# Biases written into the accumulator's bank by ScalarE, in place of bias matmuls

## The chip, the cores and the metric

The kernel runs on one core of a Trainium2 chip. A core has five engines that run side by side and wait for each other by semaphores: PE (TensorE, matmuls into PSUM), DVE (VectorE), ACT (ScalarE), POOL (GpSimd) and SP, which issues most transfers. PSUM has eight banks, each one 128 x 512 f32 tile; PE writes there, ACT and DVE read and write there. The metric is the device time of one execution in microseconds (us), lower is better: 1836.86 us before, the median of 3 runs (1835.32 to 1838.39).

## The reference

x is 16 matrices of 512 x 512 ("layers" m or l below). Each goes through four stages, the fourth a recurrence over the layers:

```python
x = x + L0(x)                       # a Laplacian along both axes, and zR * y * (1 - y)
z = relu(x @ Wd[id] + bd[id])       # L1: a bottleneck of 128, weights picked by an id of the layer
y = x + z @ Wu[id] + bu[id]
x = x + layernorm(y) * g[id] + b[id]
x = x + L2(x)                       # the same form as L1, other weights
h = layernorm(gelu(x @ W1 + b1)) * g1 + be1          # L3: 512 -> 2048
phi = layernorm(h @ W2 + b2) * g2 + be2              # 2048 -> 512
s = (1 - a[l]) * s + a[l] * phi[l]
if (l + 1) % 4 == 0:
    s = layernorm(gelu(concat(s, ckpt) @ Wt + bt)) * gt + bet
x = x + s
```

## The kernel before

Products are taken in f16 with every operand split into a high and a low part, three matmuls for each product (high by high, high by low, low by high). A layer has four tiles of 128 rows. The first product of L3 (512 -> 2048) is cut into four blocks of 512 columns, so there are 16 x 4 x 4 = 256 blocks. The whole kernel is written as a row of **slots**, one for each block q: PE does `up_block(q)` (12 matmuls 128 x 512 into bank `hp[q % 2]`, and one more that adds the bias), then what table `SLOT` lists for the slot, then `down_block(q - 3)` (12 matmuls into `phi`). Slots -9 to -1 are the start, slots from 256 on the end. Sixteen slots are one layer of L3. The table spreads the work of the next layer's first stages ("front") over them: `D` is a bottleneck product down (12 matmuls, in slots 3 and 10 of 16), `U` a product up (3 matmuls and one for the bias, in slots 4 to 7 for L1 and 11 to 14 for L2), `T` a transposition through SP's queue, `XG` adds ln_b into the residual on POOL, `LP` and `L0` are the Laplacian on POOL and DVE, `CW` the split of the picked weights, `UA` and `UB` the split of the up product's bias. `MX` (25 matmuls) is the mixing with Wt, at every fourth layer. D, U and X (transposes on PE, layer 0 alone) share the banks `fp[0..3]`.

After `up_block(q)`, ACT takes gelu of the bank in place (L657), copies the high part (L649) and takes squares (L663); DVE makes the low part (`late<-hp,late`, "lo" below, `hidden`), SP transposes it, and `down_block(q)` runs three slots later. `up_block(q)` may start when lo of q - 2 is done (L1050). After a `U`, DVE runs `y<-fp,xr` (L832), bn_stats, bn_aggr, `y<-y,tiny,vec`, then, in the next slot, `normed`: `xr<-y,tiny,xr`, which waits for POOL's reciprocal root (`tiny<-tiny`, two instructions). Where layer data are transposed next, ACT (`turn`, `hl<-xr`) copies the high part and DVE the low part.

All engines run their lists in order; nothing is scheduled at run time. Within a slot g, DVE's order is: normed and bottleneck of slot g - 1, lo of block g - 1, turns of g, then the other events of g, then `adapted` (y and its statistics). ACT's is: turns of g, gelu and copies of block g, then the other events. POOL's is: XG, T, the L3 items (SA, PA, PB: statistics and the addition of s), the root for U, LP. SP's is: the transposition of block g - 1, T's of g, then loads.

## Time and profile before

| | |
|---|---|
| median of 3 runs | 1836.86 us (1835.32 to 1838.39) |
| the profiled execution | 1838.43 us, its span 1836.7 us |
| mean granted TensorE clock | 0.979 |
| busy share PE / DVE / ACT / POOL | 94% / 73% / 43% / 45% |
| bias matmuls, L1056 and L1118 | 256 and 128 |

A busy PE is not a PE at its peak, since matmuls overlap: one matmul of 512 columns is shown with 380 ns, but the next starts 0.216 us after it. How much PE could do is read from the distance of starts, and what it waits for from the idle time ahead of a group.

### The profile page before, as it was taken

The page shows a single profiled execution, that of the slowest core. Times are in us where ns is not written, and L with a number is a line of the kernel's source. Part 1 is how long each engine was busy: PE and PEld are TensorE (multiplying, and loading weights), DVE is VectorE, ACT ScalarE, POOL GpSimd, SP SyncE. Part 2 cuts the span into 40 slices and gives each one's busy share as a digit, 9 for nine tenths or more (in the row PEclk, how much of TensorE's full clock was granted, in tenths as well). Part 3 has the DMA queues.
Part 4 walks back from the last instruction along what each step waited for, and adds up shares of the span by engine and source line. Part 5 has one row for each costly group of instructions (what it writes and reads, how often), then busy time and mean ns, then how long its engine had stood idle before and what let it go on. Part 6 is the DMA issues. An engine that isn't in the chain of part 4 may idle for free.

```text
span 1836.7 us, 25635 instructions
## 1 busy us (share of the span) xinstructions
PE 1721.0 (94%) x7855; PEld 770.2 (42%) x7855; DVE 1340.9 (73%) x2037; ACT 793.5 (43%) x1782; POOL 820.5 (45%) x1068
## 2 busy tenths in 40 slices
PE   3768879999999999999999999999999999999997
PEld 2323334444444444444444444444444444444443
DVE  7877757788776877878776887778677787877433
ACT  4543333454444444444444444444444344444331
POOL 2462535455433545545344554535444453543112
PEclk9879889999999999999999999999999999999999
DMA  8145354655646565665647455575646446554422
GB/s 298 47 111 119 81 131 99 132 116 112 142 92 135 102 138 109 113 142 108 145 92 144 87 110 144 106 148 115 143 94 138 92 97 150 110 118 96 81 52 52
DMA packets 550753, 213.06 MB, mean 116 GB/s; under 512 B 503090, under 2 KB 519506, under 8 KB 547928
## 3 DMA queue, kind: packets, MB, share of 16 engines
q1 hardware_dynamic: 548064, 204.08, 52.5%
q10 hardware_dynamic: 2552, 7.34, 1.0%
q8 instruction: 63, 1.03, 0.2%
q14 instruction: 74, 0.61, 0.1%
HBM read 71.88 MB, written 16.78 MB: 48 GB/s over the span
## 4 chain that ended last, share of the span: by engine, by line
PE 45%; DVE 21%; POOL 12%; issue 10%; DMA 5%; SPq 4%; ACT 2%; DVEq 0%; POOLq 0%; ACTq 0%
PE phi L1068 17%; PE hp L1054 17%; DVE late L799 4%; POOL tiny L524 4%; PE fp L1138 4%; PE fp L1032 3%; DMA late<-late 3%; DVE tiny L834 3%; POOL lh L524 3%; DVE y L799 3%; DVE xr L799 2%; POOL x L524 2%; POOL la L524 2%; DVE hl L799 2%; PE fp L1120 2%
## 5 line engine op out<-in xcount | busy, mean ns | idle before, releaser
L1054 PE MATMUL hp<-w1s,x3t 128*128 128x512 f16 x3072 | 709.4, 381 | 29.0 <-DVE late L799 28.8
L1068 PE MATMUL phi<-w2s,late 128*128 128x512 f16 x3072 | 709.4, 381 | 7.4 <-DVE w2s L799 7.4
L524 POOL TENSOR_TENSOR tiny<-tiny 128x1 f32<-128x1 f32 x544 | 264.2, 486 | 769.9 <-DVE tiny L803 536.6
L1054 PEld LDWEIGHTS hp<-w1s,x3t 128*128 128x128 f16 x3072 | 299.2, 98 | 401.5 <-DVE late L799 39.2
L1068 PEld LDWEIGHTS phi<-w2s,late 128*128 128x128 f16 x3072 | 301.6, 98 | 374.7 <-issue 16.0
L657 ACT ACTIVATE hp<-hp 128x512 f32<-128x512 f32 x256 | 148.7, 581 | 385.4 <-PE hp L1056 384.0
L799 DVE SCALAR_TENSOR_TENSOR late<-hp,late 128x512 f16<-128x512 f32 x256 | 174.6, 682 | 71.0 <-ACT late L663 70.7
L799 DVE SCALAR_TENSOR_TENSOR xr<-y,tiny,xr 128x512 f32<-128x512 f32 x128 | 176.2, 1377 | 65.5 <-POOL tiny L524 65.5
L649 ACT ACTIVATE hl<-xr 128x512 f16<-128x512 f32 x120 | 75.5, 629 | 327.0 <-DVE xr L799 314.2
L649 ACT ACTIVATE late<-hp 128x512 f16<-128x512 f32 x256 | 153.0, 598 | 64.3 <-DMA late<-late 56.7
L663 ACT ACTIVATE late<-hp 128x512 f16<-128x512 f32 x256 | 151.4, 591 | 0.0
L524 POOL TENSOR_TENSOR xr<-xr,late 128x512 f32<-128x512 f32 x52 | 66.5, 1278 | 154.9 <-DVE late L799 154.9
L799 DVE SCALAR_TENSOR_TENSOR la<-x,coef,la 128x512 f32<-128x512 f32 x64 | 53.1, 830 | 107.1 <-POOL la L524 106.9
L799 DVE SCALAR_TENSOR_TENSOR y<-fp,xr 128x512 f32<-128x512 f32 x128 | 87.6, 684 | 50.9 <-PE fp L1120 50.9
L1032 PE MATMUL fp<-ft,ws 128*128 128x512 f16 (+1 forms) x396 | 89.7, 382 | 23.2 <-DMA ft<-hl 11.1
L524 POOL TENSOR_TENSOR lh<-xin 128x510 f32<-128x510 f32 x120 | 109.4, 931 | 0.0
L1120 PE MATMUL fp<-ws,zs 128*128 128x512 f16 x372 | 101.9, 383 | 0.0
L524 POOL TENSOR_TENSOR xr<-x,vec 128x512 f32<-128x512 f32 x64 | 86.9, 1358 | 33.4 <-DMA vec<-in_L_cond_ln_b 20.6
L799 DVE SCALAR_TENSOR_TENSOR hl<-xr,hl 128x512 f16<-128x512 f32 x120 | 89.6, 747 | 14.3 <-ACT hl L649 7.2
L799 DVE SCALAR_TENSOR_TENSOR y<-y,tiny,vec 128x512 f32<-128x512 f32 x124 | 96.0, 774 | 4.6 <-DVE tiny L803 0.2
L1056 PE MATMUL hp<-b1r,ones 128*128 128x512 f16 x256 | 97.1, 379 | 0.0
L834 DVE BATCH_NORM_STATS2 tiny<-y 128x6 f32<-128x512 f32 x128 | 88.9, 695 | 4.4
(133 smaller groups left out, 1687.7 us busy)
## 6 DMA issues: line engine op xcount, KB each, us to landing
xin<-in_x SPq DMA_DIRECT2D x16, 1024.0 KB
out<-xr SPq DMA_DIRECT2D x48, 256.0 KB, 2.9
wraw<-in_L_cond_W SPq DMA_DIRECT2D x32, 256.0 KB, 3.1
xin<-in_x SPq DMA_DIRECT2D x32, 252.0 KB
wraw<-in_L_cond_down_w SPq DMA_DIRECT2D x16, 256.0 KB, 2.8
wraw<-in_L_cond_up_w SPq DMA_DIRECT2D x16, 256.0 KB, 3.5
vec<-in_L_cond_ln_g SPq DMA_DIRECT2D x16, 256.0 KB, 3.9
vec<-in_L_cond_ln_b SPq DMA_DIRECT2D x16, 256.0 KB, 4.5
```

The costliest lines, as they stand in the source:

```text
L524: pool.tensor_tensor(out_, a, b, op).then_inc(done, 1)
L649: act.activation(out_, in_, ACT.Copy, scale=scale).then_inc(done, 1)
L657: act.activation(h, h, ACT.Gelu, scale=1.0 / WS, accum_out=hst[:, n % 2, 0, fc:fc + 1])\
L663: act.activation(hs[:, b, 1], h, ACT.Square, accum_out=hst[:, n % 2, 1, fc:fc + 1]).then_inc(sq_done, 1)
L799: dve.scalar_tensor_tensor(out_, a, sc, b, op0, op1).then_inc(done, 1)
L834: dve.bn_stats(bn, y[:, :]).then_inc(bnf_done, 1)
L1032: last = pe.matmul(out_, lhs(u, a), rhs(v, b), start=(q == 0 and t == 0), stop=(q == n - 1 and t == 2))
L1054: pe.matmul(h, x3t[:, u, k, j * P:(j + 1) * P], w1s[:, v, k, cols], start=(k == 0 and u == 0 and v == 0), stop=False)
L1056: pe.matmul(h, ones[:, 0], b1r[:, cols], start=False, stop=True).then_inc(w1_done, 1)
L1068: last = pe.matmul(phi[:, n % 2], ht[:, q % 4, u, k], w2s[:, v, NT * fc + k], start=(fc == 0 and k == 0 and t == 0), stop=(fc == FB - 1 an ...
L1120: last = pe.matmul(bank, zs[:, u, j * P:(j + 1) * P], ws_of(w)[:, v, 1], start=False, stop=(u == 1))
L1138: last = pe.matmul(fp[:, 3], left, wts[:, v, NT * h + k], start=False, stop=(h == 0 and k == NT - 1 and t == 2))
```

## The change

From slot 32, 33, 38 or 43 on (by q % 4), the bias matmul of `up_block(q)` goes: b1 is loaded once as 128 equal rows (`BL`), and ACT copies it, times 256, into the bank before the products accumulate onto it (`seed`). For the up products of layers 2 to 15 the same is done by `US`, from a 128-row load of up_b (256 KB in place of 4 KB and 4 KB) from which POOL subtracts ln_b (`UD`); `UA` and `UB` go for these. 221 + 112 = 333 bias matmuls go. `hp` has three banks (block q waits for lo of q - 3), `fp` three (MX has one of them, so D and U of layers from 1 on take turns in two). DVE makes lo first in a slot, ahead of normed. `XG` from the second of four tiles on waits for the y of the tile before. LP and L0 are spread more evenly, their buffer lh is single from layer 2 on, the load of layer 3's x comes in slot 20 in place of 17, the load and split of Wt in slots 34 to 50 in place of 9 to 15, and the last eight of 16 centrings of W2 go from ACT and POOL (`CG`, `CP`) to DVE (`CE`).

```diff
+SEEDED = (32, 33, 38, 43)
+SEEDED_UP = 2
+
+
+def is_seeded(q):
+    return q >= SEEDED[q % FB]
...
+def place_bias(at, c, w):
+    if w < 2 * SEEDED_UP:
+        at(c, ("UA", w))
+        at(c + 1, ("UB", w))
+    else:
+        at(c, ("UD", w))
...
-    at(2, ("UA", 2 * m))
-    at(3, ("UB", 2 * m), ("D", 0, m, None), ("XG", 0, m, 0), ("LR", 2 * m + 1))
+    place_bias(at, 2, 2 * m)
+    at(3, ("D", 0, m, None), ("XG", 0, m, 0), ("LR", 2 * m + 1))
     for j in range(NT):
+        if m >= SEEDED_UP:
+            at(3 + j, ("US", 0, m, j))
...
-        at(5 if m == 2 else 1, ("LX", m))
-    for r, c in enumerate({1: (16, 17, 18, 19), 2: (14, 15, 16, 17)}.get(m, (7, 8, 14, 15))):
+        at({2: 5, 3: 4}.get(m, 1), ("LX", m))
+    for r, c in enumerate({1: (16, 17, 18, 19), 2: (11, 13, 15, 17), 3: (8, 10, 12, 14)}.get(m, (5, 8, 11, 14))):
         at(c, ("LP", m, r))
-        at(c + 1, ("L0", m, r))
+        at(c + 1 + (m > 2), ("L0", m, r))
...
-    2: [("XG", 1, 0, 2), ("XL", 1, 2), ("U", 0, 0, 3), ("D", 1, 0, 2), ("LH", 0)] + chunks("CE", 0, 4)
-       + chunks("CG", 8, 12) + chunks("CP", 8, 12),
-    3: [("X", 1, 3), ("LO", 0), ("U", 1, 0, 2), ("LH", 1)] + chunks("CE", 4, 8) + chunks("CG", 12, 16)
-       + chunks("CP", 12, 16),
-    4: [("XG", 1, 0, 3), ("XL", 1, 3), ("X", 2, 2), ("LO", 1), ("D", 1, 0, 3), ("LH", 2)],
-    5: [("XL", 2, 2), ("LO", 2), ("U", 1, 0, 3), ("LH", 3), ("SI",)],
+    2: [("XG", 1, 0, 2), ("XL", 1, 2), ("U", 0, 0, 3), ("D", 1, 0, 2), ("LH", 0)] + chunks("CE", 0, 4),
+    3: [("X", 1, 3), ("LO", 0), ("U", 1, 0, 2), ("LH", 1)] + chunks("CE", 4, 8),
+    4: [("XG", 1, 0, 3), ("XL", 1, 3), ("X", 2, 2), ("LO", 1), ("D", 1, 0, 3), ("LH", 2)] + chunks("CE", 8, 12),
+    5: [("XL", 2, 2), ("LO", 2), ("U", 1, 0, 3), ("LH", 3), ("SI",)] + chunks("CE", 12, 16),
...
-for _c, _event in {9: ("WTL", 0), 11: ("WT", 0), 12: ("WTL", 1), 15: ("WT", 1), 16: ("B2L",), 18: ("B2",)}.items():
+for _c, _event in {34: ("WTL", 0), 40: ("WT", 0), 41: ("WX", 0), 42: ("WTL", 1), 49: ("WT", 1), 50: ("WX", 1),
+                   51: ("B2L",), 54: ("B2",), 55: ("BX",),
+                   22: ("BL", 0), 23: ("BL", 1), 31: ("BL", 2), 37: ("BL", 3)}.items():
...
-    BANK[_e] = _i % (4 if _e[0] == "X" or _e[2] == 0 else 3)
+    BANK[_e] = min(range(3 if _e[0] == "X" or _e[2] == 0 else 2), key=lambda b: _turn[b])
+    _turn[BANK[_e]] = _i
...
-        hp = ctx.enter_context(nc.psum_tensor("hp", [P, 2, D], F32))
-        fp = ctx.enter_context(nc.psum_tensor("fp", [P, 4, D], F32))
+        hp = ctx.enter_context(nc.psum_tensor("hp", [P, 3, D], F32))
+        fp = ctx.enter_context(nc.psum_tensor("fp", [P, 3, D], F32))
...
-                wait(sp, ubl_done, w)
                 if w >= 2:
                     sp.wait_ge(relu_done, down_of(w % 2, w // 2 - 1, NT - 1))
-                for n, t in enumerate((up_b[w % 2], ln_b[w % 2])):
-                    sp.dma_start(ubr[2 * n:2 * n + 2], t[bass.ds(i, 1)].to_broadcast([2, D])).then_inc(ubr_ld, 16)
+                wait(sp, ubl_done, min(w, 2 * SEEDED_UP))
+                if w < 2 * SEEDED_UP:
+                    for n, t in enumerate((up_b[w % 2], ln_b[w % 2])):
+                        sp.dma_start(ubr[2 * n:2 * n + 2], t[bass.ds(i, 1)].to_broadcast([2, D])).then_inc(ubr_ld, 16)
+                else:
+                    wait(sp, us_done, (w - 2 * SEEDED_UP) * NT)
+                    sp.dma_start(ub[:, :], up_b[w % 2][bass.ds(i, 1)].to_broadcast([P, D])).then_inc(ubr_ld, 16)
...
-                if e[0] == "CP":
-                    w = w2_raw[e[1]]
-                    pool.wait_ge(s_gw, e[1] - 2 * NT + 1)
-                    pool.wait_ge(s_cs, 3)
-                    tt(w, w, mean, ALU.subtract, s_cep)
...
+                    if m > 0 and j > 0:
+                        pool.wait_ge(yf_done, UP[y_, m, j - 1] + 1)
...
+                if e[0] == "UD":
+                    w = e[1]
+                    pool.wait_ge(ubr_ld, ubr_loads(w))
+                    wait_vec(pool, w)
+                    tt(ub[:, :], ub[:, :], vec[:, 1], ALU.subtract, ud_done)
...
-                wait(pool, l0x, i - 1)
-                c = xin[:, r + 1]
-                tt(lh[:, b, 1:D - 1], c[:, 0:D - 2], c[:, 2:D], ALU.add, l0h)
-                tt(lh[:, b, 0:D:D - 1], c[:, 1:D - 1:D - 3], c[:, 1:D - 1:D - 3], ALU.add, l0h)
+                wait(pool, l0x, i - (m < 2))
...
+            def seed(q):
+
+                act.wait_ge(lo_done, q - 2)
+                k = q % FB
+                act.wait_ge(bias_ld[k], 16)
+                bank = hp[:, q % 3]
+                if k == 3:
+                    bank = bank.rearrange("p (h n) -> p h n", h=2)
+                copy(bank, b1t[k], seed_done, scale=WS)
...
+                if e[0] == "US":
+                    _, y_, m, j = e
+                    act.wait_ge(ud_done, 2 * m + y_ - 2 * SEEDED_UP + 1)
+                    last = LAST_IN["U", y_, m, j]
+                    count, of = {"D": (zlo_done, DOWN), "U": (yf_done, UP)}[last[0]]
+                    act.wait_ge(count, of[last[1:]] + 1)
+                    copy(fp[:, BANK["U", y_, m, j]], ub[:, :], us_done, scale=WS)
...
+                if 0 <= g + 1 < NQ and is_seeded(g + 1):
+                    seed(g + 1)
...
+                if 0 <= g - 1 < NQ:
+                    hidden(g - 1)
                 for e in SLOT.get(g - 1, ()):
                     normed(e)
                 for e in SLOT.get(g - 1, ()):
                     bottleneck(e)
-                if 0 <= g - 1 < NQ:
-                    hidden(g - 1)
...
-                wait(pe, lo_done, q - 1)
-                cols, h = slice(fc * D, (fc + 1) * D), hp[:, q % 2]
+                wait(pe, lo_done, q - 2)
+                cols, h = slice(fc * D, (fc + 1) * D), hp[:, q % 3]
+                if is_seeded(q):
+                    pe.wait_ge(seed_done, seeds_of(q))
+                else:
+                    pe.matmul(h, ones[:, 0], b1r[:, cols], start=True, stop=False)
                 for k in range(NT):
                     for u, v in ((0, 0), (0, 1), (1, 0)):
-                        pe.matmul(h, x3t[:, u, k, j * P:(j + 1) * P], w1s[:, v, k, cols],
-                                  start=(k == 0 and u == 0 and v == 0), stop=False)
-                pe.matmul(h, ones[:, 0], b1r[:, cols], start=False, stop=True).then_inc(w1_done, 1)
+                        last = pe.matmul(h, x3t[:, u, k, j * P:(j + 1) * P], w1s[:, v, k, cols],
+                                         start=False, stop=(k == NT - 1 and u == 1),
+                                         skip_group_check=is_seeded(q))
+                last.then_inc(w1_done, 1)
...
-                    pe.wait_ge(ubl_done, w + 1)
-                    bank = take(e)
-                    pe.matmul(bank, ones[:, 1], ubs_of(w)[:, :], start=True, stop=False)
+                    if m >= SEEDED_UP:
+                        pe.wait_ge(us_done, SEED[y_, m, j] + 1)
+                        bank = fp[:, BANK[e]]
+                    else:
+                        pe.wait_ge(ubl_done, w + 1)
+                        bank = take(e)
+                        pe.matmul(bank, ones[:, 1], ubs_of(w), start=True, stop=False)
```

PE, from the `D` of slot 91 on: `hp<-w1s` is the first product, `phi<-w2s` the second, L1118 (`ubs`) and L1056 (`b1r`) the bias matmuls. Before:

```order
L1032 MATMUL fp<-ft,ws 128x512 x12
L1068 MATMUL phi<-w2s,late 128x512 x12
L1054 MATMUL hp<-w1s,x3t 128x512 x12
L1056 MATMUL hp<-b1r,ones 128x512
L1118 MATMUL fp<-ubs,ones 128x512
L1120 MATMUL fp<-ws,zs 128x512 x3
L1068 MATMUL phi<-w2s,late 128x512 x12
L1054 MATMUL hp<-w1s,x3t 128x512 x12
```

and after:

```order
L1107 MATMUL fp<-ft,ws 128x512 x12
L1148 MATMUL phi<-w2s,late 128x512 x12
L1133 MATMUL hp<-w1s,x3t 128x512 x12
L1204 MATMUL fp<-ws,zs 128x512 x3
L1148 MATMUL phi<-w2s,late 128x512 x12
L1133 MATMUL hp<-w1s,x3t 128x512 x12
```

Both bias rows are gone; the rest stands as it stood.

DVE, from the y of slot 91 (layer 6 of L2, first tile) to the y of slot 92; `late<-hp,late` is lo, `xr<-y,tiny,xr` is normed, `hl<-xr,hl` a turn's low part, the last row but one PB. Before:

```order
L799 SCALAR_TENSOR_TENSOR y<-fp,xr 128x512
L834 BN_STATS tiny<-y 128x6
L803 BN_AGGR tiny<-tiny 128x2
L799 SCALAR_TENSOR_TENSOR y<-y,tiny,vec 128x512
L799 SCALAR_TENSOR_TENSOR xr<-y,tiny,xr 128x512
L799 SCALAR_TENSOR_TENSOR late<-hp,late 128x512
L799 SCALAR_TENSOR_TENSOR hl<-xr,hl 128x512
L799 SCALAR_TENSOR_TENSOR late<-late,tiny 128x512
L799 SCALAR_TENSOR_TENSOR y<-fp,xr 128x512
```

and after:

```order
L874 SCALAR_TENSOR_TENSOR y<-fp,xr 128x512
L909 BN_STATS tiny<-y 128x6
L878 BN_AGGR tiny<-tiny 128x2
L874 SCALAR_TENSOR_TENSOR y<-y,tiny,vec 128x512
L874 SCALAR_TENSOR_TENSOR late<-hp,late 128x512
L874 SCALAR_TENSOR_TENSOR xr<-y,tiny,xr 128x512
L874 SCALAR_TENSOR_TENSOR hl<-xr,hl 128x512
L874 SCALAR_TENSOR_TENSOR late<-late,tiny 128x512
L874 SCALAR_TENSOR_TENSOR y<-fp,xr 128x512
```

lo has moved ahead of normed, so that nothing stands any more between normed and the turn that reads its result.

ACT, in slots 92 and 93 (`hl<-` turns, `hp,tiny<-hp` gelu, `late<-hp` and `late,tiny<-hp` copy and squares). Before:

```order
L649 ACTIVATE hl<-xr 128x512
L657 ACTIVATE hp,tiny<-hp 128x512
L649 ACTIVATE late<-hp 128x512
L663 ACTIVATE late,tiny<-hp 128x512
L649 ACTIVATE hl<-x 128x512
L657 ACTIVATE hp,tiny<-hp 128x512
L649 ACTIVATE late<-hp 128x512
L663 ACTIVATE late,tiny<-hp 128x512
```

and after (`fp<-ub` is US, `hp<-b1c` and `hp<-brows` are seeds of two blocks, from buffers that hold b1):

```order
L712 ACTIVATE hp<-b1c 128x512
L712 ACTIVATE hl<-xr 128x512
L720 ACTIVATE hp,tiny<-hp 128x512
L712 ACTIVATE late<-hp 128x512
L726 ACTIVATE late,tiny<-hp 128x512
L712 ACTIVATE fp<-ub 128x512
L712 ACTIVATE hp<-brows 128x512
L712 ACTIVATE hl<-x 128x512
L720 ACTIVATE hp,tiny<-hp 128x512
L712 ACTIVATE late<-hp 128x512
L726 ACTIVATE late,tiny<-hp 128x512
```

A seed of the next block stands ahead of each turn and gelu, a US behind the squares.

## Rows read from the trace of the kernel before

**Rows 1.** The page: busy us (share of the span) and instructions of each engine.

```profile
PE 1721.0 (94%) x7855; PEld 770.2 (42%) x7855; DVE 1340.9 (73%) x2037; ACT 793.5 (43%) x1782; POOL 820.5 (45%) x1068
```

**Rows 2.** Stretches of 16 slots: us, then busy PE, PEld, DVE, ACT, POOL, clock, DMA.

```profile
211.00:339.70 128.70, 105.73 (x462) 45.78 (x461) 89.92 (x133) 48.95 (x111) 62.21 (x74) 0.92 0.47 103
339.70:444.00 104.30, 100.73 (x458) 44.61 (x457) 81.47 (x125) 46.81 (x108) 51.75 (x66) 0.98 0.61 124
...
665.50:765.80 100.30, 98.75 (x458) 44.47 (x457) 77.39 (x120) 46.05 (x106) 50.84 (x64) 1.00 0.58 124
...
1402.00:1511.20 109.20, 109.20 (x507) 49.51 (x506) 81.03 (x128) 49.18 (x112) 50.25 (x67) 1.00 0.56 118
```

**Rows 3.** Groups by line and shape: busy us, mean ns, idle before.

```profile
L799 DVE SCALAR_TENSOR_TENSOR xr<-y,tiny,xr 128x512 f32<-128x512 f32 x128 | 176.2, 1377 | 65.5 <-POOL tiny L524 65.5
...
L1056 PE MATMUL hp<-b1r,ones 128*128 128x512 f16 x256 | 97.1, 379 | 0.0
...
L1118 PE MATMUL fp<-ubs,ones 128*128 128x512 f16 x124 | 47.6, 384 | 3.8 <-DVE zs L799 3.7
...
L799 DVE SCALAR_TENSOR_TENSOR ubs<-ubr,tiny,ubs 4x512 f16<-4x512 f32 x31 | 31.7, 1021 | 0.1
...
L649 ACT ACTIVATE late<-xr 128x512 f32<-128x512 f32 x16 | 10.0, 625 | 0.0
...
L799 DVE SCALAR_TENSOR_TENSOR late<-late,bg,rows 128x512 f32<-128x512 f32 x8 | 8.7, 1141 | 0.0
```

**Rows 4.** Timeline of PE in slot 72: start us, us, instruction.

```profile
613.66 2.75 PE L1054 MATMUL hp<-w1s,x3t 128*128 128x512 f16 x12
...
616.25 0.38 PE L1056 MATMUL hp<-b1r,ones 128*128 128x512 f16 x1
616.47 2.75 PE L1068 MATMUL phi<-w2s,late 128*128 128x512 f16 x12
```

**Rows 5.** Waits over the whole span: us in total, times, longest us.

```profile
DVE xr L799 <- POOL tiny L524: 65.5, 128, 0.9
...
PE hp L1054 <- DVE late L799: 28.8, 20, 4.4
```

**Rows 6.** Timeline of PE, slots 12 to 20.

```profile
182.43 4.83 PE L1032 MATMUL fp<-ft,ws 128*128 128x512 f16 x12 [8.85 <-DVE ws L799]
...
219.31 5.16 PE L1054 MATMUL hp<-w1s,x3t 128*128 128x512 f16 x12 [4.43 <-DVE late L799]
...
256.12 5.28 PE L1032 MATMUL fp<-ft,ws 128*128 128x512 f16 x12 [11.08 <-DMA ft<-hl]
```

**Rows 7.** Timeline of DVE, slot 12.

```profile
178.15 2.29 DVE L799 SCALAR_TENSOR_TENSOR wts<-late,wts 128x2048 f16<-128x2048 f32 x1 [7.66 <-ACT wts L649]
```

**Rows 8.** Timeline of SP, slot 19.

```profile
240.77 2.44 SPq L384 DMA_DIRECT2D xin<-in_x  x7
```

**Rows 9.** Timeline of DVE, slots 92 to 94.

```profile
744.22 0.68 DVE L799 SCALAR_TENSOR_TENSOR y<-fp,xr 128x512 f32<-128x512 f32 x1
...
747.24 1.68 DVE L799 SCALAR_TENSOR_TENSOR xr<-y,tiny,xr 128x512 f32<-128x512 f32 x1 [0.51 <-POOL tiny L524]
748.84 0.68 DVE L799 SCALAR_TENSOR_TENSOR late<-hp,late 128x512 f16<-128x512 f32 x1
...
754.09 0.75 DVE L799 SCALAR_TENSOR_TENSOR xr<-y,tiny,xr 128x512 f32<-128x512 f32 x1 [0.51 <-POOL tiny L524]
```

**Rows 10.** Timeline of POOL, the same slots.

```profile
744.38 1.28 POOL L524 TENSOR_TENSOR xr<-xr,late 128x512 f32<-128x512 f32 x1 [2.68 <-DVE late L799]
745.99 1.14 POOL L524 TENSOR_TENSOR tiny<-tiny 128x1 f32<-128x1 f32 x2 [0.34 <-DVE tiny L803]
747.11 1.26 POOL L524 TENSOR_TENSOR xr<-xr,vec 128x512 f32<-128x512 f32 x1
```

**Rows 11.** Timeline of ACT, slot 92.

```profile
742.28 0.63 ACT L649 ACTIVATE hl<-xr 128x512 f16<-128x512 f32 x1 [4.62 <-DVE xr L799]
```

104 lines of the change are left out of this document (65 added, 39 removed).

## The prediction

> **What bounds the kernel now.** I read the page's busy shares first, then the windows by 16 slots, then the timeline of PE, then the waits. PE is shown busy for 94% of the span [rows 1], but that line can't tell waiting from pipelining, so the distance of starts decides. In slot 72 the 12 matmuls of the first product start at 613.66 and the bias matmul at 616.25: 2.59 us, 0.216 each; the bias matmul holds PE until 616.47, 0.22 more [rows 4]. A stretch without mixing has 16 x 25 matmuls of the blocks, 24 of D and 8 x 4 of U, 456 in all, 98.5 us at that pace; it takes 104.3 from 339.7 on and 100.3 from 665.5 on. One with mixing has 506, 109.2 us, and from 1402.0 takes just that [rows 2]. So from slot 32 (339.7 us) on PE runs at its pace with a few us of waiting per stretch. From there to the end 6751 matmuls stand, 1457 us, in 1497 us of span: 40 us of waits and tail. Ahead of it PE is not the bound: slots 16 to 31 need 99 us and take 128.7, at a granted clock of 0.92, partly the lower level, 1.2 GHz, after long waits [rows 2].
>
> **The PE part.** 221 bias matmuls of first products and 112 of up products go, each worth the 0.216 us by which it delays the next start, though the profile shows 0.379 and 0.384 us for one [rows 3, 4]: 333 x 0.216 = 71.9 us. All lie from slot 20 on, nearly all where PE is saturated. A bias matmul ahead of a wait of PE gives nothing; the wait of a first product for lo comes 20 times [rows 5], so at most 4 us are lost. Bounds: 68 and 72; I take 72.
>
> **What ACT takes over.** 333 copies of 128 x 512 f32. No row shows one from SBUF into PSUM; the nearest, SBUF to SBUF, takes 625 ns [rows 3]. That is 208 us on top of 793.5 [rows 1], 55% of the span. ACT is nowhere near the bound, so throughput costs nothing. The order may: a seed waits for lo of q - 3 and stands behind ACT's work of slot q - 2, a turn that waits for normed included. In slot 92 that turn came after 4.62 us of waiting [rows 11]. UB's DVE part leaves: 28 of 31 at 1.02 us, 29 us [rows 3]. POOL gets 28 subtractions, some 1.26 us like the one at 747.11 [rows 10], 35 us on an engine at 45% [rows 1].
>
> **The third hp bank.** PE waits 28.8 us for lo [rows 5]. With the bank a first product may come one slot later behind DVE, 5 to 6 us; for an unseeded block that covers every one of these waits, whose longest is 4.4. For a seeded block part is taken back: the seed stands behind normed of slot q - 3's U, a turn (0.63), gelu and copies (about 2) and itself (0.6). What is left over today's gate I put at 2 to 3 us.
>
> **The start.** Three waits go by name. In slot 12 the D of layer 1 waits 8.85 us for the split of its weights and then runs 4.83 us in place of 2.75, the first half at the lower clock [rows 6]; DVE stood 7.66 us behind ACT's copy of Wt and worked 2.3 on it [rows 7]. Wt moves to slots 40 to 50, where DVE gets 4.6 us in slots without a U. What is late next is the load of the down bias, a few us less late, so 9 of the 11 us come back. In slot 20 the D of layer 2 waits 11.08 us for a transposition and runs 5.28 us [rows 6]. SP is in order: the load of layer 3's x stands in slot 17 but waits for a Laplacian that DVE makes in slot 18, and goes out at 240.77 [rows 8], with the transpositions of slots 17 to 19 queued behind it. In slot 20 that load no longer blocks anything; 13.6 us at stake, 11 taken. In slot 17 the first product waits 4.43 us for lo and runs 5.16 [rows 6], 6.8 us, which the third bank covers with some 3 us of smaller waits of this kind up to slot 31. Eight centrings move to DVE in slots 4 and 5, at 1.14 us each 9 us [rows 3], while POOL and ACT lose theirs; bounds +9 (DVE delays the transposes of layer 0) and -5 (its waits for a POOL that was centring); I take +2. Two fp banks in place of three ask only for the y or the D two turns back, a slot old; nothing. Sum: -9 - 11 - 10 + 2 = -28, and I allow -15 to -43.
>
> **DVE in the runs of four U.** Here something is paid back. Three changes meet between two y. (a) The XG addition of POOL no longer lies beside normed: normed takes 1.68 us beside POOL's addition at 747.11 and 0.75 without one [rows 9, 10]. The mean of 1377 ns over 128 [rows 3] says that 86 were slowed by 0.93; I expect half of these to be rid of it, since LP now starts behind the root in slots 5, 11 and 14: -40 us of DVE in all. (b) lo no longer stands between normed and the turn, so DVE waits for ACT's copy, 0.63 us [rows 11] and two handovers, 0.75 us, 8 times a stretch; in exchange lo covers the 0.51 us of waiting for the root [rows 5, 9]. (c) XG now waits for y and POOL does it first in the slot, then the addition of s or a root of L3, then the root for U. In slots 4, 5, 11, 12 and 13 both stand ahead: from the end of y 1.26, 1.28 and 1.14 us [rows 10] make 3.8 us, against 2.4 that DVE has to do; 1.4 us of wait, 5 times.
>
> Per stretch without mixing: UB -2, (a) -3, (b) +6 - 4, (c) +7: +4 us, against 22.9 us in which DVE is idle today (100.3 - 77.4) [rows 2]. Over the stretch DVE stays below PE, which needs 93.3 (432 x 0.216). Within a run it doesn't: from the first y to the fourth I count 23 to 25 us, with a Laplacian pair in slots 7 and 13, where PE now needs 3 x 27 x 0.216 = 17.5. The lag of 6 to 8 us stands against about 5 of leeway. So PE waits some 0 to 5 us per stretch, where it waited 2 to 6. Between the ends, no wait left in slots 32 to 255 (-25) and twice today's (+30), I take +8.
>
> A rule of the Trainium skill speaks against (a): "SBUF — State Buffer", section Who interferes with whom, has a DVE instruction with two SBUF inputs contend with a POOL one that reads SBUF, whoever issues first keeping the shared ports to its end. The rows on normed agree with it. By it `y<-y,tiny,vec`, which has two such inputs and now lies beside XG's end, inherits up to 0.4 us, 84 times, 34 us of DVE instead of none; an estimate by that rule alone would put a third of it, some 10 us, on top of the sum.
>
> **Sum.** 1838.43 (the profiled execution) - 72 - 28 + 8 = 1746; the median of the runs lies 1.6 lower, so 1745.
>
> **The rivals.**
> 1. *DVE becomes the bound in the runs of four.* For it: its work in a run exceeds PE's new time. Against: 22.9 us of idle time a stretch to catch up. If PE waits 7 to 8 us a stretch, +55 over 14 in place of +8, the start gives 15 to 28: 1785 to 1800 at worst, 1775 as its centre.
> 2. *PE doesn't wait at all after slot 32.* The third bank and the even Laplacian hold the lag; the start gives all 43: 1838 - 72 - 25 - 43 - 2 = 1696; I give its centre as 1705.
> 3. *Slower: the root chain on POOL.* XG's new wait puts POOL one addition behind every y, and in-order normed, turn, gelu and seed hang on it. Were (b) and (c) with nothing hidden, 8 x 0.75 + 5 x 1.4 = 13 us a stretch, 14 stretches, 182 us: 1838 - 72 - 28 + 182 = 1920. It decides from 100 / 14 = 7.1 us per stretch that reach PE; 22.9 us of idle DVE speak against it.
> 4. *The change does not do what it says for time*: removed matmuls stood where PE waits anyway for ACT or DVE. Then only the start gains: 1810. Rows of a stretch at exactly PE's pace exclude most of that.
>
> **How the numbers follow.** Forecast (1725 to 1765) 0.53; rival 1 0.20; rival 2 0.20; rival 3 0.03; rival 4 0.04. The range for 8 in 10 takes most of rivals 1 and 2: 1708 to 1785. 0.2% of the time, 3.7 us, is about what a measurement of this kernel can tell from no change. Faster by more: 0.95; within: 0.02; slower by more: 0.03.
>
> **What will show it.** In the windows a stretch without mixing should take 93 to 98 us (432 matmuls) and one with mixing about 104 (482); if they stand near 101, rival 1 is right, and the waits should then name the seed (a PE first product that waits for ACT) rather than lo. The wait of DVE's normed for POOL's root should grow in number of us (65.5 today) and its mean fall from 1377 ns to about 1050. The D of slots 12 and 20 should follow their first product at once. ACT's busy time should be near 1000 us, seeds at 0.6 us. The forecast is wrong if slots 0 to 31 don't shrink by 15 to 43 us, or if the matmul starts are no longer 0.216 us apart.

## The result, and the profile after

The changed kernel takes 1822.49 us (median, 1819.69 to 1827.68), the kernel before in the same comparison 1837.05: ratio 0.9923, interval 0.9907 to 0.9939. That is 14.6 us faster, where 92 were forecast. The profiled execution has a span of 1818.1 us, 1836.7 before, 18.6 less; the sums below are of these two spans.

The page of the changed kernel, busy us (share of the span) and instructions, beside [rows 1]:

```profile
PE 1664.0 (92%) x7522; PEld 739.9 (41%) x7522; DVE 1294.1 (71%) x2017; ACT 933.5 (51%) x2079; POOL 854.6 (47%) x1087
```

The 333 matmuls are gone (7855 to 7522), and PE is busy for a smaller share. So it waits more. Where, the same windows of about 16 slots show as in [rows 2] (us, then busy PE, PEld, DVE, ACT, POOL, clock, DMA):

```profile
193.20:304.60 111.40, 100.42 (x452) 44.55 (x451) 80.71 (x124) 50.65 (x116) 59.73 (x72) 0.95 0.60 125
...
530.30:636.70 106.40, 104.32 (x483) 47.00 (x482) 76.69 (x121) 56.94 (x129) 51.10 (x65) 1.00 0.54 122
636.70:741.40 104.70, 97.36 (x433) 42.73 (x432) 75.77 (x121) 57.57 (x131) 54.38 (x68) 0.97 0.59 126
...
1598.80:1693.80 95.00, 93.31 (x433) 42.14 (x432) 68.39 (x117) 55.14 (x129) 39.12 (x55) 1.00 0.59 118
```

Slots 16 to 31 take 111.4 us in place of 128.7, and slot 32 begins 32.5 us earlier (first products at 304.6, before at 337.1). But a stretch without mixing (the third row), which has 24 matmuls less than before, takes 104.7 us in place of 100.3; at 0.216 us its 432 matmuls need 93.3. One with mixing (the second row) takes 106.4 in place of 109.2, and needs 104.1. Of the stretches without mixing only slots 224 to 239 (the last row), where no further layer's Laplacian is left for POOL and DVE, come near PE's pace, 95.0. From slot 32 to the end the kernel became 14 us longer, though 325 x 0.216 = 70 us of matmuls left it: there are 84 us of new lateness. Counted start by start, what PE's matmuls start later than 0.216 us behind each other sums to 31.5 us from slot 32 on before, 115.6 after. Not all of it is waiting: behind a wait some matmuls start 0.43 us apart, at the lower granted clock (1.2 GHz). Such starts make 25 of the 115.6 us, and 5 of the 31.5; the clock stands at its lower level for 51 us from slot 32 on, 7 us before. So about 20 of the 84 us are the clock's, behind the new waits. The waits are:

```profile
PE hp L1133 <- ACT hp L712: 33.1, 11, 4.7
PE fp L1107 <- DMA ft<-hl: 32.9, 11, 9.1
...
PE fp L1204 <- DVE zs L874: 16.5, 9, 3.3
PE fp L1204 <- ACT fp L712: 10.2, 9, 1.9
```

These are waits of the whole span (us, times, longest). The wait for lo of [rows 5] has gone; first products now wait for their seed, the D of an adapter for the transposition of its input, U for the split of its input and for its seed. Each of the four hangs on DVE, directly or through ACT. Its groups and ACT's (busy us, mean ns, idle before), beside [rows 3]:

```profile
L874 DVE SCALAR_TENSOR_TENSOR late<-hp,late 128x512 f16<-128x512 f32 x256 | 174.8, 683 | 165.5 <-ACT late L726 165.5
L874 DVE SCALAR_TENSOR_TENSOR xr<-y,tiny,xr 128x512 f32<-128x512 f32 x128 | 142.4, 1113 | 92.7 <-issue 90.7 <-POOL tiny L585 2.0
L874 DVE SCALAR_TENSOR_TENSOR y<-y,tiny,vec 128x512 f32<-128x512 f32 x124 | 117.1, 944 | 4.4
...
L874 DVE SCALAR_TENSOR_TENSOR hl<-xr,hl 128x512 f16<-128x512 f32 x120 | 86.8, 723 | 78.9 <-ACT hl L712 78.9
...
L712 ACT ACTIVATE fp<-ub 128x512 f32<-128x512 f32 x112 | 67.3, 601 | 0.0
L712 ACT ACTIVATE hp<-brows 128x512 f32<-128x512 f32 x109 | 65.5, 600 | 5.6 <-DVE late L874 5.6
```

DVE is less busy than before, and waits more: for ACT's squares ahead of lo, for the root ahead of the final sum (xr, "normed"; the row says `issue`, but in the tile below POOL's root ends 0.10 us before the sum starts), for ACT's copy ahead of the turned tile's second half (hl).

One tile shows the new order. DVE from y of slot 84 to y of slot 85:

```profile
670.08 0.69 DVE L874 SCALAR_TENSOR_TENSOR y<-fp,xr 128x512 f32<-128x512 f32 x1 [0.26 <-PE fp L1204]
...
671.82 0.91 DVE L874 SCALAR_TENSOR_TENSOR y<-y,tiny,vec 128x512 f32<-128x512 f32 x1
672.65 0.68 DVE L874 SCALAR_TENSOR_TENSOR late<-hp,late 128x512 f16<-128x512 f32 x1
674.73 0.75 DVE L874 SCALAR_TENSOR_TENSOR xr<-y,tiny,xr 128x512 f32<-128x512 f32 x1 [1.41 <-issue]
676.18 0.69 DVE L874 SCALAR_TENSOR_TENSOR hl<-xr,hl 128x512 f16<-128x512 f32 x1 [0.70 <-ACT hl L712]
...
677.82 0.69 DVE L874 SCALAR_TENSOR_TENSOR y<-fp,xr 128x512 f32<-128x512 f32 x1
```

and POOL beside it:

```profile
670.90 1.27 POOL L585 TENSOR_TENSOR xr<-x,vec 128x512 f32<-128x512 f32 x1 [7.99 <-DVE y L874]
672.12 1.72 POOL L585 TENSOR_TENSOR xr<-xr,late 128x512 f32<-128x512 f32 x1
673.81 0.82 POOL L585 TENSOR_TENSOR tiny<-tiny 128x1 f32<-128x1 f32 x2
```

POOL stands 7.99 us before XG and starts it when y ends; another tile's sum follows; the root of this tile, whose input is there at 671.8, comes third, at 673.81. DVE waits 1.41 us for it, and from the start of y to the start of xr 4.65 us pass, 3.02 before. In return xr takes 0.75 us, not the 1.68 that it takes beside a POOL sum.

How this reaches PE is seen in slots 88 to 90, on ACT:

```profile
698.77 0.63 ACT L712 ACTIVATE hl<-xr 128x512 f16<-128x512 f32 x1 [6.08 <-DVE xr L874]
699.31 0.58 ACT L720 ACTIVATE hp<-hp 128x512 f32<-128x512 f32 x1
...
702.75 0.60 ACT L712 ACTIVATE hp<-brows 128x512 f32<-128x512 f32 x1
```

and on PE:

```profile
697.81 2.75 PE L1148 MATMUL phi<-w2s,late 128*128 128x512 f16 x12
703.49 2.79 PE L1133 MATMUL hp<-w1s,x3t 128*128 128x512 f16 x7 [2.93 <-ACT hp L712]
```

(The view ends inside the last row's product.) The copy of the turned tile waits 6.08 us for xr and holds the activation of the slot and, behind that, a copy of the next weights (1.06 us), a step of the Laplacian (0.81) and the seed of block 90; the first product of slot 90 starts 0.14 us after that seed ends. All 11 waits for such a seed, 33.1 us, stand behind a turned tile's copy in this way, 9 of them for xr.

### The profile page after: what moved, and what is told of

It reads as the page before. It is cut to its first block and busy times, and to the rows that moved or that the text cites. A ratio compares the mean times of both kernels' runs of the same rounds, so it can differ in the third digit from the quotient of the medians.

```text
span 1818.1 us, 25804 instructions
## 1 busy us (share of the span) xinstructions
PE 1664.0 (92%) x7522; PEld 739.9 (41%) x7522; DVE 1294.1 (71%) x2017; ACT 933.5 (51%) x2079; POOL 854.6 (47%) x1087
## 5 line engine op out<-in xcount | busy, mean ns | idle before, releaser
L1133 PE MATMUL hp<-w1s,x3t 128*128 128x512 f16 x3072 | 717.1, 384 | 33.1 <-ACT hp L712 33.1
L874 DVE SCALAR_TENSOR_TENSOR xr<-y,tiny,xr 128x512 f32<-128x512 f32 x128 | 142.4, 1113 | 92.7 <-issue 90.7
L585 POOL TENSOR_TENSOR xr<-xr,vec 128x512 f32<-128x512 f32 x60 | 80.1, 1335 | 157.1 <-issue 157.1
L874 DVE SCALAR_TENSOR_TENSOR y<-y,tiny,vec 128x512 f32<-128x512 f32 x124 | 117.1, 944 | 4.4
L585 POOL TENSOR_TENSOR xr<-xr,late 128x512 f32<-128x512 f32 x52 | 77.7, 1495 | 69.1 <-DVE late L874 69.1
L585 POOL TENSOR_TENSOR la<-la,xin 128x512 f32<-128x512 f32 x60 | 92.0, 1533 | 10.1 <-ACT la L854 10.1
```

The lines of the kernel that those rows point to most:

```text
L585: pool.tensor_tensor(out_, a, b, op).then_inc(done, 1)
L874: dve.scalar_tensor_tensor(out_, a, sc, b, op0, op1).then_inc(done, 1)
L1133: last = pe.matmul(h, x3t[:, u, k, j * P:(j + 1) * P], w1s[:, v, k, cols], start=False, stop=(k == NT - 1 and u == 1), skip_group_check=is ...
```

## The experiments

All times are medians; each is compared with the kernel before on the same chip (1838 to 1841 us there), and differences of 2 to 3 us between kernels of different comparisons tell nothing. Run lengths that are given below are from the start of y in slot 84 to that in slot 87, and from 91 to 94.

**XG's new wait taken out.**

```diff
-                    if m > 0 and j > 0:
-                        pool.wait_ge(yf_done, UP[y_, m, j - 1] + 1)
```

> The changed kernel without the new wait of POOL's sum XG (the next tile's xr) for y of the tile before it. What it tells: whether the 84 us of new waits of PE behind slot 32 (115.6 us there, 31.5 before) come from the root that stands behind XG on POOL (y to the start of xr took 4.5 to 5.0 us in slots 4, 5, 11 and 12, 3.0 before). Theory A, the late root is the cause: some 1.4 us come back in five of eight tiles of a stretch of 16 slots, 7 us of the chain for 6 us of PE's new waits, so 14 stretches give 40 to 80 us: 1745 to 1780. Theory B, the half product (lo) that DVE now does first in each slot, and which waits for ScalarE's squares (165.5 us, 70.7 before), is the cause: within 10 us of 1822. Theory C, ScalarE's queue (the turn's copy waits for DVE and holds the activation and the seed behind it), whatever DVE does: within 10 us. Against A: the final sum of each tile would meet XG on POOL again and go from 1.11 back towards 1.38 us on average, +29 us of DVE time, and the product with the scale from 0.94 back to 0.77, -21 us.

1779.29 us, ratio 0.9683 (0.9667 to 0.9700): 43 us less than the changed kernel. Theory A holds, at the low end of its 40 to 80 us; the waits for ACT's squares (164.5 us) stay, against B. The same tile on DVE, and POOL beside it:

```profile
658.27 0.69 DVE L872 SCALAR_TENSOR_TENSOR y<-fp,xr 128x512 f32<-128x512 f32 x1 [0.26 <-PE fp L1202]
...
660.70 0.68 DVE L872 SCALAR_TENSOR_TENSOR late<-hp,late 128x512 f16<-128x512 f32 x1
661.30 1.68 DVE L872 SCALAR_TENSOR_TENSOR xr<-y,tiny,xr 128x512 f32<-128x512 f32 x1
...
665.31 0.69 DVE L872 SCALAR_TENSOR_TENSOR y<-fp,xr 128x512 f32<-128x512 f32 x1
```

```profile
658.09 1.27 POOL L585 TENSOR_TENSOR xr<-xr,late 128x512 f32<-128x512 f32 x1 [6.03 <-DVE late L872]
660.05 1.15 POOL L585 TENSOR_TENSOR tiny<-tiny 128x1 f32<-128x1 f32 x2 [0.69 <-DVE tiny L876]
661.17 1.26 POOL L585 TENSOR_TENSOR xr<-x,vec 128x512 f32<-128x512 f32 x1
```

The root comes as soon as its input is there, DVE doesn't wait ahead of xr, and xr is slow again (1.68 us) beside XG. From y to y 7.04 us pass, 7.74 with the wait: 1.41 us of wait, partly paid by the faster sum. Over four tiles it adds up: 23.02 us against 24.90 in slots 84 to 87, 20.69 against 22.37 in 91 to 94, 3.6 us a stretch, and 14 x 3.6 = 50 us, against 43 measured.

**DVE's half product lo behind the adapter's steps, as before.**

```diff
-                if 0 <= g - 1 < NQ:
-                    hidden(g - 1)
                 for e in SLOT.get(g - 1, ()):
                     normed(e)
                 for e in SLOT.get(g - 1, ()):
                     bottleneck(e)
+                if 0 <= g - 1 < NQ:
+                    hidden(g - 1)
```

> The changed kernel with DVE's order of before: in each slot the adapter's steps, then the half product lo of the hidden block (it stood first). Theory A (late root): within 10 us of 1822, or slower, since the root's wait is then no longer covered in part by lo. Theory B (lo first makes DVE wait for ScalarE's squares inside a run of four tiles): DVE's wait for squares falls from 165 to about 70 us, which is 6.8 us a stretch, PE's waits fall by as much: 1740 to 1790. Theory C: within 10 us. A fourth case: a late lo makes the seed and the first products late, since the third bank gives only one slot more: 1830 to 1860.

1844.27 us, ratio 1.0024 (1.0012 to 1.0037) to the kernel before and 22 us slower than the changed kernel. DVE's wait for squares did fall (85.5 us), but that of normed for the root rose to 163.5, ACT's for lo ahead of a first product's seed from 32.7 to 81.2, and PE's for the seed from 33.1 to 42.8. So theory B fell; the fourth case of the expectation came. lo first is one of the change's gains.

**Both edits, and both with the laps where they were.**

```diff
-    for r, c in enumerate({1: (16, 17, 18, 19), 2: (11, 13, 15, 17), 3: (8, 10, 12, 14)}.get(m, (5, 8, 11, 14))):
+    for r, c in enumerate({1: (16, 17, 18, 19), 2: (14, 15, 16, 17)}.get(m, (7, 8, 14, 15))):
         at(c, ("LP", m, r))
-        at(c + 1 + (m > 2), ("L0", m, r))
+        at(c + 1, ("L0", m, r))
```

> Both edits: no wait of XG for y, and lo behind the adapter's steps as before. If A and B each hold part of the 84 us, this is the sum of both gains and the fastest of the four, 1740 to 1780. If C holds (ScalarE's queue couples the turn's copy, the activation and the seed), it stays over 1800. Then y to xr takes 3.0 us in all tiles, as before, and the waits are still there.

> As the run with both edits, and the laps of the next x (POOL's three sums and DVE's two) back in slots 7, 8, 14, 15 and one later, from 5, 8, 11, 14 and two later. It tells whether the laps' place in the runs of four tiles costs anything. If DVE has no time to spare inside the runs (slots 4 to 7 and 11 to 14), two of four laps' 1.5 us leave them: 1 to 3 us a stretch less, 15 to 40 us less than the run with both edits. If not, within 5 us of it.

1803.33 us and 1805.15. Lo last costs 24 us without the wait too, and the wait costs 41 with lo last (1844.27), so the two are nearly additive. The run with both edits, expected to be the fastest of the four, isn't. Moving the laps (LP and L0) back changed nothing there, but see below.

**The wait alone, in the kernel before.** The two lines of the first experiment added to it.

> The kernel before with one line of the change alone: POOL's sum XG waits for y of the tile before it. Without that wait the changed kernel took 1779.3 instead of 1822.5 us. Theory A (the wait puts the root behind XG and costs by itself, whatever the rest of the change does): y to the start of xr grows from 3.0 to 4.5 to 5.0 us in five of eight tiles of a stretch, and this one is slower than 1837, though by less than 43 us, since PE still has its 333 bias matmuls (72 us) to cover DVE's lag: 1845 to 1870. Rival A2 (the wait only costs since the half product now stands first in DVE's queue, or since PE has become faster): within 5 us of 1837.

1888.38 us, ratio 1.0261 (1.0244 to 1.0278): 48 us slower, more than I gave it. The wait costs its whole price even where PE has its bias matmuls. One stretch, slots 96 to 111, in the kernel before and in this one:

```profile
765.80:865.50 99.70, 98.72 (x457) 44.42 (x456) 77.76 (x120) 46.30 (x107) 51.60 (x64) 1.00 0.64 130
781.50:887.80 106.30, 99.92 (x456) 43.74 (x456) 76.97 (x121) 46.59 (x109) 50.37 (x65) 1.00 0.62 122
```

The 456 matmuls need 98.5 us; they take 106.3 in place of 99.7, with DVE busy for 77.0, no more than before. The runs of four of slots 84 to 94 take 21.93 and 20.71 us, 20.28 and 18.76 without the wait: 3.6 us once more, 14 times 50. So the kernel before had hardly any room either: its stretches stood near PE's pace and at the same time near that of the chain through DVE and ACT.

**The first products' seeds undone; the up products' seeds undone** (both without XG's wait).

```diff
-SEEDED = (32, 33, 38, 43)
+SEEDED = (NQ, NQ, NQ, NQ)
```

> The changed kernel without XG's wait (1779.3 us), and with no seed for the first products: the bias matmul stands there in all slots (221 matmuls of 0.216 us come back on PE, 221 copies of 0.60 us leave ScalarE, the four loads of the bias are gone). If PE sets the pace, 221 x 0.216 = 48 us come back: 1827. If the seeds themselves make PE wait (ScalarE's queue holds them; 17.8 us of PE's waits are for a seed), and DVE's lag is the rest of the 78 us of stalls that stand behind slot 32, the bias matmuls fill time in which PE waits, and only part comes back: 1795 to 1815.

```diff
-SEEDED_UP = 2
+SEEDED_UP = L
```

> The changed kernel without XG's wait (1779.3 us), and with no seed for the up products: bias matmuls again in all four tiles of both adapters of layers 2 to 15 (112 more, and 2 more of the first products since their last bias is loaded later), small bias rows instead of the 256 KB load and POOL's subtraction. 114 x 0.216 = 25 us if PE sets the pace: 1804. If the up seeds make ScalarE late (112 copies of 0.60 us that stand ahead of a turn's copy), less: 1779 to 1795.

1795.69 us and 1783.74. 221 matmuls, 48 us, brought 16.4; 114 matmuls, 25 us, brought 4.4, less than the runs of that kernel differ among themselves (1778.69 to 1786.95). The second run also has the small bias rows of before in place of the 256 KB load and POOL's subtraction, and loads the last bias of the first products in slot 48 (two seeds less).

**No seed at all** (without XG's wait, both edits above).

> The changed kernel without XG's wait (1779.3 us) and with no seed at all: all 333 bias matmuls stand on PE again, and of the change only the third bank with the half product first, the start's order, the laps' slots and the loads remain. Each kind of seed alone brought far less than its matmuls: 16.4 us for 221 (48 us of matmuls), 4.4 us for 112 (25 us). Theory: the bias matmuls filled time in which PE now waits for DVE's and ScalarE's chain, and what the two kinds bring adds up to 20 to 30 us: 1799 to 1810, so the rest of the gain on 1838, some 30 us, is the start's. Rival: each kind alone leaves PE waiting at the same places that the other would free, and together they bring most of their 72 us: 1830 to 1850.

1792.04 us: all 333 seeds together are worth 12.8 us in this order of DVE, less than the 20 to 30 expected. One stretch (slots 80 to 95) without seeds:

```profile
633.10:731.60 98.50, 98.50 (x458) 44.66 (x457) 77.65 (x120) 45.81 (x107) 52.81 (x66) 1.00 0.61 127
```

and the same slots with them:

```profile
625.90:726.20 100.30, 95.63 (x433) 42.22 (x432) 76.01 (x119) 57.00 (x130) 54.31 (x67) 0.98 0.61 130
```

PE never waits in the first, and 24 matmuls less make the second not shorter but 1.8 us longer. What the seeds do bring comes from three of the stretches with mixing (104.5 us in slots 64 to 79, 109.2 without seeds) and the last two. Of the 46 us by which this seedless kernel is faster than before, 33 lie ahead of slot 32 (303.7 against 337.1 us) and the rest behind it, where PE's late starts fell from 31.5 to 18.8 us.

**The turned tile's copy on ACT behind the activations** (without XG's wait): the loop over `early(e)` follows `hidden(g)` in each slot.

> The changed kernel without XG's wait (1779.3 us), and on ScalarE the copy of a turned tile behind the three activations of the hidden block of its slot instead of ahead of them. ScalarE waits 288 us in 85 slots for DVE's xr with this copy at the head, and the activations, and the next seed, stand behind it. Theory C (this coupling makes PE wait for seeds, and DVE for the squares, 164 us): PE's waits for seeds (17.8 us) and for zs fall, 1755 to 1775. Rival: the copy is on the chain y, xr, hl, transpose, down product; 1.9 us and more later in each turn it makes PE's down products wait longer (28 us now): 1785 to 1810.

1883.21 us, 104 more. ACT's copy is on the chain itself: DVE's waits for it rise from 138.5 to 341.6 us, and PE waits 81.9 us for DVE's split of the adapter's weights, 1.6 us without the edit. My rival had the copy on the chain, but named PE's wait for the transposition, which fell from 28.0 to 13.4 us; the cost is some five times what it gave.

**The laps back** (without XG's wait, lo first), and in slots 7, 9, 13, 15.

> The changed kernel without XG's wait (1779.3 us), with the laps (POOL's three sums for the next x and DVE's two steps) in slots 7, 8, 14, 15 and one later as before, from 5, 8, 11, 14 and two later. In the run without the wait y to xr took 4.98 us in slot 12 and 3.92 in slot 6, 3.03 elsewhere, behind the laps' sums of slots 11 and 5 on POOL. Theory A3 (a late root costs, wherever it comes from): 2.8 us a stretch of root leave, 10 to 30 us less: 1750 to 1770. Rival: with one buffer for the neighbours' sum POOL waits in slot 8 for DVE's steps of slot 8, and DVE for POOL's product in slots 8 and 15 (107 us before, 5 now): 1780 to 1800.

> As the run before it, with the laps in slots 7, 9, 13, 15 and one later: no two of them in slots next to each other, so the one buffer makes no wait, and one of four stands within the second run of four tiles. Theory A3: y to xr takes 3.0 us in slots 6 and 12, one of slot 14 is late: 1755 to 1772. Rival: the same as now within 5 us, since what the root gains in slots 6 and 12 the later laps give back.

1794.67 and 1804.65 us. The new place of the laps is worth 15 us, and theory A3 is wrong in both: in the first of them the runs of four are shorter (21.09 and 17.22 us) and the whole is slower, with DVE waiting 113.8 us for POOL's product where it waited 5.1. A run's length alone decides nothing; the sum over the stretch does. The second, in which no two laps stand in neighbouring slots, wasn't rid of that wait (138.2 us) and missed both of its expectations.

**DVE: the turned tile's second half behind the slot's other steps** (without XG's wait; lo first).

```diff
+                late_turn = 40 <= g and g % 16 not in (0, 1)
-                for e in SLOT[g]:
-                    turn(e)
+                if not late_turn:
+                    for e in SLOT[g]:
+                        turn(e)
...
+                if late_turn:
+                    for e in SLOT[g]:
+                        turn(e)
                 for e in SLOT[g]:
                     adapted(e)
```

> The changed kernel without XG's wait (1779.3 us), and on DVE the second half of a turned tile (hl lo) behind the slot's other steps (laps, sums, weights) instead of ahead of them, but for slots 0 and 1 of each 16. DVE waits 76 us in 130 of them for ScalarE's copy of the same tile; the half product that hid this wait before stands first now. Theory T (that idle time of DVE counts in the runs of four tiles): the other steps hide it, 10 to 25 us less: 1755 to 1770. Rival: the lo is on the chain y, xr, hl, transpose, down product, and PE's waits for the transposes (28 us) grow: 1785 to 1800.

1749.36 us, ratio 0.9523 (0.9507 to 0.9539): faster than both kernels, by 89 and 73 us, and 30 us less than without this order, where 10 to 25 were expected. The stretch of slots 80 to 95 and the one of 128 to 143:

```profile
621.00:717.20 96.20, 93.56 (x434) 42.16 (x433) 75.38 (x118) 56.14 (x129) 54.52 (x67) 1.00 0.64 135
922.80:1026.90 104.10, 104.10 (x484) 47.19 (x483) 79.91 (x123) 58.55 (x133) 53.98 (x67) 1.00 0.58 126
```

DVE does the same work (75.4 us) in 96.2 us in place of 100.3, since it spends ACT's copy time on other steps: its wait ahead of `hl<-xr` falls from 76.4 to 21.5 us. The stretch with mixing is at PE's pace to the tenth.

**That order with the wait; without seeds; in the kernel before; and in slots 0 and 1 too.**

> The changed kernel as it is, XG's wait included, with DVE's second half of a turned tile behind the slot's other steps. Without XG's wait this order takes 1749.4 us. Theory L (leeway: what the wait costs is what the chain's lag exceeds PE's time by, so with 30 us won elsewhere part of the 43 us is absorbed): 1765 to 1780. Rival F (a fixed price, as in the kernel before, 48 us, and in the changed one, 43 us): 1790 to 1797.

1798.62 us: over the whole kernel the wait costs 49 us here too, and nothing of it is absorbed by the 30 us won elsewhere. Theory L's part on this fell.

> The kernel of 1749.4 us (no XG wait, DVE's turn behind the other steps) with no seed: 333 bias matmuls on PE. With DVE's old order the seeds brought only 12.8 us (1792.0 without, 1779.3 with). Theory L: PE kept its own pace in slots 80 to 240 without seeds (98.4 us a stretch, 456 x 0.216), so the new order can give almost nothing here, 1785 to 1792, and the seeds' worth is now 36 to 43 us of their 72. Rival: the seeds cost something in themselves, and are worth 13 us in any order: 1762.

1786.70 us: the seeds are worth 37 us here, as theory L gave, 13 before. In itself the order gains 5 us without them and 30 with them: neither is worth much without the other.

> The kernel before with that order of DVE alone (half product, then the slot's other steps, then the turned tile's second half). It has 31.5 us of PE's waits behind slot 32, 20.5 of them first products that wait for the half product, and DVE waits only 30 us for the turn's copy, since the half product stands between. Theory L: nothing to win on the turn, within 8 us of 1838. Rival: the order is good by itself, 1810 to 1825.

1847.13 us, ratio 1.0038 (1.0024 to 1.0052): nothing to win in the kernel before, where lo stood between the two halves and DVE waited 30 us for the copy.

> The kernel of 1749.4 us with the turned tile's second half last in slots 0 and 1 of each 16 too. There the split of the next adapter's weights or a pair of laps would stand ahead of a tile that the next down product waits for: 1750 to 1760. If no chain runs through these two slots, 1743 to 1749.

1772.32 us, 23 more, worse than either expectation: PE's waits for the transposition rise again from 17.2 to 32.8 us. In slots 0 and 1 the tile is one that the next D waits for.

**POOL: the root first, XG behind it; and XG then waiting for the final sum** (in the kernel of 1749.4 us).

```diff
-                for kinds in (("XG",), ("T",), ("SA", "PA", "PB", "MN", "MB"), ("U",), ("LP", "UD")):
+                for kinds in (("XG",), ("T",), ("SA", "PA", "PB", "MN", "MB"), ("U",), ("XG1",), ("LP", "UD")):
                     for e in SLOT[g]:
-                        if e[0] in kinds:
+                        if (e[0] + "1" if e[0] == "XG" and e[2] and e[3] else e[0]) in kinds:
```

`XG1` is an XG of the second to fourth tile, from layer 1 on.

> The kernel of 1749.4 us (no XG wait, DVE's turn behind the other steps), with POOL's sum XG of the next tile behind the root of this tile in each slot of a run of four, from layer 1 on; it starts where the root ends and so lies beside the final sum of the same tile. With the wait for y and XG first it took 1798.6. Theory R (the wait's price is the late root alone): y to xr stays 3.0 us, all final sums take 1.67 us as most do now: 1745 to 1760. Rival: XG late by itself is what costs, since y of the next tile waits for it: 1785 to 1800.

The second run has this as well:

```diff
+                    if m > 0 and j > 0:
+                        pool.wait_ge(xn_done, UP[y_, m, j - 1] + 1)
```

> As the run before it, and XG waits for the final sum (xr) of the tile before it, so that it lies beside neither that nor the product with the scale. If contention is worth its duration (0.93 us in some 60 of 128 final sums, two thirds of them in runs that set the pace), 1725 to 1745. If POOL's sum then falls beside DVE's next steps with two SBUF inputs (the laps, the turned tile's second half) and slows these instead, within 5 us of the run before it.

1778.62 and 1795.45 us, neither what any theory gave. In the first y to xr stays at 3.0 us but for slots 86 and 92, and the sum is slow in nearly all tiles, 1552 ns on average, 1340 in the kernel of 1749.4 us. Its groups on DVE:

```profile
L872 DVE SCALAR_TENSOR_TENSOR xr<-y,tiny,xr 128x512 f32<-128x512 f32 x128 | 198.7, 1552 | 6.4 <-issue 4.3 <-POOL tiny L585 2.0
...
L872 DVE SCALAR_TENSOR_TENSOR hl<-xr,hl 128x512 f16<-128x512 f32 x120 | 103.9, 866 | 22.3 <-ACT hl L710 21.9
```

The runs of four are 0.9 us longer each, 1.9 a stretch, 26 us in 14 against 29 measured. In the second

```profile
L874 DVE SCALAR_TENSOR_TENSOR xr<-y,tiny,xr 128x512 f32<-128x512 f32 x128 | 115.6, 903 | 50.5 <-issue 46.3 <-POOL tiny L585 4.3
L874 DVE SCALAR_TENSOR_TENSOR hl<-xr,hl 128x512 f16<-128x512 f32 x120 | 115.1, 959 | 24.0 <-ACT hl L712 23.1
...
L874 DVE SCALAR_TENSOR_TENSOR x<-lh,coef,la 128x512 f32<-128x512 f32 x60 | 70.6, 1176 | 2.1
```

the sum is at 903 ns, but the turned tile's half and the laps' step pay for it (740 and 825 ns in the kernel of 1749.4 us), and roots of slots 86 and 92 come at 4.9 and 6.1 us behind POOL's waiting. Contention was moved, not removed.

What the runs say in one table: pairs that differ only in XG's place or wait, run lengths in slots 84 to 87 and 91 to 94, fourteen times their growth, the growth summed over the runs of layers 2 to 15 in the traces, and the time.

| pair | runs of four, us | x 14 | all 14 layers | measured |
|---|---|---|---|---|
| kernel before, wait added | 20.28 + 18.76 to 21.93 + 20.71 | 50 | 52 | 48 |
| changed kernel, wait removed | 24.90 + 22.37 to 23.02 + 20.69 | -50 | -46 | -43 |
| the same with lo last, wait removed | 24.89 + 23.57 to 23.02 + 21.88 | -50 | -49 | -41 |
| kernel of 1749.4 us, wait added | 21.41 + 20.61 to 23.29 + 22.29 | 50 | 47 | 49 |
| the same, XG behind the root | 21.41 + 20.61 to 22.35 + 21.52 | 26 | 27 | 29 |
| the same, and behind the final sum | 21.41 + 20.61 to 23.01 + 22.35 | 47 | 39 | 46 |

Within such a pair, what the runs of four grow by arrives in the time nearly in full, but only as a sum over the kernel. Stretch by stretch it doesn't. In the kernel of 1749.4 us the wait makes the runs 3.1 to 3.2 us longer in the three stretches with mixing that stand at PE's pace (slots 64 to 79, 128 to 143, 192 to 207), and these stretches only 1.1 us; XG behind the root makes these runs 1.9 us longer, and these stretches not at all. The other stretches from slot 48 to 239 grow by 3 to 6 us with the wait, mostly more than their runs. So where PE really sets the pace there is leeway, and elsewhere a late start costs more than itself; the sums agree since the two nearly cancel. In the last row the fit of the times fourteen is luck, as the column beside it shows. Over pairs that move other work (the laps) the sums don't agree at all.

## Why the prediction was wrong

Direction right, size wrong: 92 us forecast, 14.6 measured, and 1822 lies outside the range. By the runs the change is made up of some -46 us without seeds and without the wait (33 of them ahead of slot 32), -13 for the seeds and +43 for XG's wait.

**The start: the sum right, one of its terms wrong.** Slot 32 begins 32.5 us earlier; 28 were given, 15 to 43 allowed. The D of slot 12 runs in 2.75 us after a wait of 1.25 in place of 8.85, 9.7 us for the 9 given. But the part for slot 20 missed: its D still waits 9.11 us (11.08 before) for a transposition and still takes 5.28 us, at the lower level (1.2 GHz), so the load that I moved out of its way was not what held it. In the trace ACT's copy into `hl` waits 4.84 us for the transposition `x3t<-hl` before it, DVE's half follows at 223.35, and the transposition that the D needs goes out at 224.07. The -11 for it was about 2; that the sum came out is luck, owed to other waits of slots 0 to 31. What of them went to the third bank and what to the order wasn't taken apart.

```profile
167.27 2.75 PE L1107 MATMUL fp<-ft,ws 128*128 128x512 f16 x12 [1.25 <-DVE ws L874]
...
227.56 5.28 PE L1107 MATMUL fp<-ft,ws 128*128 128x512 f16 x12 [9.11 <-DMA ft<-hl]
```

**The PE part: the matmuls right, their worth wrong.** 333 left, starts stayed 0.216 us apart. They were priced at 72 us because PE was saturated. It was, but so, to within some 2 us a stretch, was the chain DVE, ACT, transposition, PE (98.5 us without seeds, 100.3 with them in slots 80 to 95). Without XG's wait the seeds are worth 12.8 us (one order of DVE) or 37 (a better one). What is saved on one of two bounds that stand level is not a gain until the other moves. How much the seeds are worth in the changed kernel itself, with the wait, wasn't run.

**What ACT takes over: the price of a seed right, the total too high.** 600 ns a seed, 625 taken. ACT's busy time grew by 140 us, not 208: the 333 seeds take 200, 28 copies for the bias (`UA`, 20 us net) and 8 centrings (6) left, and an instruction of ACT can start 0.52 us after one that takes 0.60, so that the rest is overlap. The queue's order, named as a possibility, did come true: 33.1 us of PE's waits are for a seed behind a turned tile.

**The third bank with lo first: undersized.** Lo first was entered as +6 - 4 us a stretch, a cost. Undoing it costs 22 and 24 us: it is a gain of 1.6 us a stretch. What the term missed is probably that an early lo frees the bank, and the seed, of the slot after: with lo last ACT waits 81.2 us for lo ahead of a seed, 32.7 with lo first.

**DVE in the runs of four: the step that failed.** (a) was near: xr fell from 1377 to 1113 ns, 34 us of DVE where 40 were given. The rule of the Trainium skill, "SBUF — State Buffer", section Who interferes with whom, was borne out in kind: in the changed kernel 50 of the 128 final sums lie beside a POOL sum and take 1.68 us, the other 78 take 0.75; and the last experiment, where the contention went into hl and the laps, agrees with it. In size its estimate of 34 us was too high: `y<-y,tiny,vec` grew from 774 to 944 ns, 21 us in all, but without the wait it stands at 867, and with the laps in their old slots too at 774 again. So the wait made 10 of the 21 us and the laps' new slots 11, which the prediction didn't have.

(c) was right in its mechanism: y to xr takes 4.65, 4.20, 3.91, 4.45, 4.98 and 4.21 us in slots 84 to 86 and 91 to 93, 8.3 us a stretch above 3.02, where I gave 7. But 3.91 and 4.98 (slots 86 and 92) stay without the wait and go with the laps' old slots, so the wait's part is 5.4, in four tiles and not five. (The three instructions that (c) adds up make 3.7 us and not 3.8.) And (a) and (c) together, -3 + 7 = +4 us a stretch, are close to the 3.6 by which the two runs grew for the wait alone.

What failed is the next sentence: that 4 us stand "against 22.9 us in which DVE is idle today", so that PE would wait 0 to 5 us a stretch and +8 in all. The idle time was no reserve. It was DVE waiting for ACT, POOL and PE in a loop whose handovers are in the chain; 3.6 us more in it came out as 41 to 49 us of time in four kernels, though DVE had its 20-odd us of "idle" in each. What little was absorbed went where PE itself sets the pace, in the three stretches with mixing named above. The term of +8 should have been: 46 us for the part of the 70 that the chain does not let through (late starts behind slot 32 sum to 77.7 us without XG's wait, 31.5 before), and 38 for the wait there (115.6 against 77.7): +84. About 20 of these are matmuls at the lower clock behind the new waits, which the prediction had ahead of slot 32 alone.

**The third rival was this mechanism**, and was priced in the right way up to its condition ("decides from 7.1 us a stretch that reach PE"): the new waits were 84 / 14 = 6.0 us a stretch. I gave it 0.03 on the strength of that same idle time. The first rival (7 to 8 us of waits a stretch, 1775) named PE's waits (8.3 us a stretch, first products waiting for the seed) but not their sum: its centre doesn't follow from its own figures, which give 1838 - 72 - 28 + 55 - 2 = 1791, and the waits grew by 84 and not by 55.

Of what was to show it: a stretch without mixing at 104.7 us, above the 101 set for rival 1, and one with mixing at 106.4 where about 104 was said; the wait for the root 92.7 us (65.5), as said; the mean 1113 ns, not quite the 1050; ACT 933.5, not 1000; the D of slot 20 late. Neither of the two signs of being wrong came: slots 0 to 31 shrank as said, and the starts stayed 0.216 us apart but for those at the lower clock. So the forecast had no sign for the way in which it failed. Rows of before that could have warned: a stretch without mixing took 100.3 us where PE needed 98.5 [rows 2], and PE waited 20 times for lo, 28.8 us [rows 5]. So the chain already reached PE in stretches that I took as saturated, and had hardly any leeway there.

## What to carry to other kernels

Idle time of an in-order engine that waits for others within a loop isn't leeway: price a new wait there at its full length per pass. Only stretches that run at the bottleneck's own pace, here three with mixing, took up part of it. Where two bounds stand level, take work off both, or neither gain shows: without XG's wait the seeds alone gave 13 us, DVE's order alone 5, both 43. A wait that is added to keep two engines off each other's ports has to be priced by what stands behind it in its engine's queue: here it cost 41 to 49 us, the milder contention already counted. Putting it behind the root that the critical path needs didn't help (46 us), and neither did XG behind the root without a wait (29).

## What the runs showed of the hardware

A copy by ACT of 128 x 512 f32 from SBUF into PSUM takes 600 ns, 27 less than the same copy from SBUF to SBUF (`late<-xr`, 627 ns), and the matmuls behind it keep their 0.216 us from start to start. DVE's `xr<-y,tiny,xr` has, but for a few, two durations, 0.75 us alone (78 of 128 in the changed kernel, 42 before) and 1.68 beside a POOL sum, with averages from 903 to 1552 ns by nothing but POOL's order and waits; what it gains in the last experiment other DVE steps with two SBUF inputs lose (hl 740 to 959, the laps' step 825 to 1176 ns). After PE's longer waits the granted clock stood at its lower level and matmuls started 0.43 us apart in place of 0.216: for 51 us from slot 32 on in the changed kernel, 7 before, 17 in the kernel of 1749.4 us.
